# Attention units in groups of three transposes and three outputs, and four value projections in other PSUM banks

### Which function is being tuned?

```python
# h: relu(layernorm(x)), 128 nodes x 384 features of each graph; H = 12 heads of HD = 32
q = _split_heads(input_graph @ Wq + bq)
k = _split_heads(input_graph @ Wk + bk)
v = _split_heads(input_graph @ Wv + bv)
scores = jnp.einsum('bhqd,bhkd->bhqk', q, k) / jnp.sqrt(jnp.asarray(HD, input_graph.dtype))
adj_e = adj[:, None, :, :]
scores = scores + beta * adj_e
scores = jnp.where(adj_e > 0, scores, jnp.asarray(-9000000000000000.0, scores.dtype))
probs = jax.nn.softmax(scores, axis=-1)
out = jnp.einsum('bhqk,bhkd->bhqd', probs, v)
```

### What does the change do?

In units from 2 on, TensorE issues three transposes (one bank), three outputs, three transposes (the other bank) and three outputs, the last unit too. The first half's V1 and V3 go to the bank of the first three transposes, V2 to that of the other three, and the second half's V3 to a bank of the head scores; the rings and the waits for the banks follow from that. ScalarE normalizes graphs 2 and 3 of the second half after its first two read-outs instead of before them.

```diff
--- before.py
+++ after.py
@@ -66,9 +66,11 @@
 FILLS_AFTER = {0: [(1, "M0")], 1: [(1, "M1")], 2: [(1, "M3")], 3: [(1, "M4")], 4: [(1, "M5")],
                6: [(1, "V0")], 8: [(1, "V1")], 10: [(1, "V2")], 13: [(1, "V3")]}
 OUTPUTS_IN = {v + SETS: (v // SETS // GROUP, v // SETS % GROUP, v % SETS) for v in range(UNITS)}
-RINGS = [(FIRST_FILLS + FILLS_BEFORE)[bank::2] for bank in range(2)]
-RINGS[0] += [(1, "M0"), (1, "M2"), (1, "M3"), (1, "M4"), (0, "O1"), (1, "V0"), (0, "O3"), (1, "V2"), (1, "O1"), (1, "O3")]
-RINGS[1] += [(1, "M1"), (0, "O0"), (1, "M5"), (0, "O2"), (1, "V1"), (1, "O0"), (1, "V3"), (1, "O2")]
+RINGS = [FIRST_FILLS[bank::2] for bank in range(2)]
+RINGS += [[(0, "V1"), (0, "V3")], [(0, "V2")], [(1, "V3")]]
+CONTEXT_BANKS, HEAD_BANK = (2, 3), 4
+RINGS[0] += [(0, "V0"), (1, "T1"), (1, "T3"), (1, "M0"), (1, "M2"), (1, "M3"), (1, "M4"), (0, "O1"), (1, "V0"), (0, "O3"), (1, "V2"), (1, "O1"), (1, "O3")]
+RINGS[1] += [(1, "T0"), (1, "T2"), (1, "M1"), (0, "O0"), (1, "M5"), (0, "O2"), (1, "V1"), (1, "O0"), (1, "O2")]
 
 
 LAST_GRAPH = (HALVES - 1, GROUP - 1)
@@ -138,6 +140,7 @@
         conv_bank = [square_bank[0], square_bank[1], dT_bank, square_bank[1]]
         mix_bank, value_bank, score_bank = banks[2:4], [banks[i] for i in (4, 7, 2, 4)], banks[5:7]
         head_bank, probsT_bank = [banks[2], banks[3], banks[4], banks[7]], banks[5:7]
+        fill_bank = ring_bank + probsT_bank + head_bank[1:2]
 
 
         ident, upper_t, lower_t, upper = (sb(n, [P, NODES]) for n in ("ident", "upper_t", "lower_t", "upper"))
@@ -273,10 +276,10 @@
             return v // SETS // GROUP, v // SETS % GROUP, range(s * TILES, (s + 1) * TILES)
 
         def bank_nth(n, what):
-            return 0 if (n, what) in RINGS[0] else 1
+            return [(n, what) in ring for ring in RINGS].index(True)
 
         def ring_of(n, what):
-            return ring_bank[bank_nth(n, what)]
+            return fill_bank[bank_nth(n, what)]
 
         def outputs_bank(n, g, s):
 
@@ -574,10 +577,16 @@
 
             def ring_free(n, what):
 
-                ring = RINGS[bank_nth(n, what)]
-                place = ring.index((n, what))
+                bank = bank_nth(n, what)
+                place = RINGS[bank].index((n, what))
                 if place:
-                    pe.wait_ge(*leaves(*ring[place - 1]))
+                    pe.wait_ge(*leaves(*RINGS[bank][place - 1]))
+                elif bank in CONTEXT_BANKS:
+
+                    pe.wait_ge(context_ready, BILINEAR * HALVES * GROUP)
+                elif bank == HEAD_BANK:
+
+                    pe.wait_ge(heads_ready, GRAPHS * ROW_TILES)
 
             def fill(n, what):
                 t, g, ring = FIRST_A + n, int(what[1]), ring_of(n, what)
@@ -617,6 +626,8 @@
                 if c == 0 and v:
 
                     pe.wait_ge(pT_ready_dve if bank else pT_ready_act, v)
+                elif c == 0:
+                    pe.wait_ge(head_value_ready, nth(0, GROUP - 1 - bank))
                 if c == 0:
                     pe.wait_ge(head_exp_done, v * TILES + bank + 1)
                 last = pe.transpose(probsT_bank[bank][:, c * NODES:(c + 1) * NODES],
@@ -651,18 +662,14 @@
                         head_scores(v // SETS + 1)
                     for item in FILLS_AHEAD.get(v, ()):
                         fill(*item)
-                    heads = OUTPUTS_IN.get(v)
-                    beside = heads and v < UNITS - 1
-                    if beside:
-                        begin_outputs(*heads)
-                    for i in range(of_unit):
-                        transpose_prob(v, i)
-                        if beside:
-                            output(*heads, i)
-                    if heads and not beside:
-                        begin_outputs(*heads)
-                        for i in range(of_unit):
-                            output(*heads, i)
+                    for bank in range(TILES):
+                        for c in range(ROWS):
+                            transpose_prob(v, bank * ROWS + c)
+                        if v in OUTPUTS_IN:
+                            if bank == 0:
+                                begin_outputs(*OUTPUTS_IN[v])
+                            for i in range(bank * ROWS, (bank + 1) * ROWS):
+                                output(*OUTPUTS_IN[v], i)
                     for item in FILLS_AFTER.get(v, ()):
                         fill(*item)
                 for v in range(UNITS, UNITS + SETS):
@@ -844,10 +851,11 @@
                     last.then_inc(head_exp_done, 1)
 
             def attention():
-                pre_norm(FIRST_A + 1, (2, 3))
                 for g in range(GROUP):
                     take(*FILLS_BEFORE[2 * g])
                     take(*FILLS_BEFORE[2 * g + 1])
+                    if g == 0:
+                        pre_norm(FIRST_A + 1, (2, 3))
                     head_exponent(g // TILES, (g % TILES,))
                 for v in range(UNITS):
                     for item in FILLS_AHEAD.get(v, ()):
```

### What does the profiler show before the change?

How to read it: one execution, slowest core, us unless ns; L and a number is a source line. 1 busy time by engine, 2 the same in 40 slices (tenths; PEclk the granted TensorE clock), 3 DMA queues, 4 the chain that set the end, 5 groups by cost and what they waited for, 6 DMA issues and landing times.

```text
span 376.2 us, 6517 instructions; the slowest of 8 cores (372.8 to 376.2 us)
## 1 busy us (share of the span) xinstructions
PE 363.5 (97%) x2240; PEld 322.6 (86%) x2240; DVE 296.1 (79%) x974; ACT 164.7 (44%) x365; POOL 119.7 (32%) x203
## 2 busy tenths in 40 slices
PE   5899999999999999999999999999999999999996
PEld 4898898898898898897788788788788778889985
DVE  3679899899868879899678699698699975446753
ACT  2423434244260242244456313353316367668880
POOL 2300780670750790861850000000010254011121
PEclk9899999999999999999999999999999999999997
DMA  7999940101002102100020003200000000000111
GB/s 176 294 251 280 145 101 8 57 0 29 37 2 74 53 1 64 63 0 2 2 64 0 1 2 126 63 2 0 2 0 1 2 0 2 3 21 24 44 44 42
DMA packets 9616, 19.55 MB, mean 52 GB/s; under 512 B 1648, under 2 KB 6640, under 8 KB 9456
## 3 DMA queue, kind: packets, MB, share of 16 engines
q1 hardware_dynamic: 9584, 19.14, 18.9%
HBM read 17.57 MB, written 1.57 MB: 51 GB/s over the span
## 4 chain that ended last, share of the span: by engine, by line
PE 77%; DVE 14%; ACT 3%; issue 2%; DMA 2%; POOL 1%; SPq 0%; DVEq 0%
PE bank L116 18%; PE bank L118 17%; PE bank L117 17%; PE bank L639 4%; PE bank L622 3%; PE bank L360 3%; PE bank L425 3%; PE bank L424 3%; PE bank L546 3%; PE bank L398 2%; DMA raw_weights<-in_weights 2%; PE bank L610 2%; DVE hT L929 1%; DVE proj L949 1%; DVE features L937 1%
## 5 line engine op out<-in xcount | busy, mean ns | idle before, releaser
L116 PE MATMUL bank<-weights_high,hT 128*128 128x384 f32 x288 | 101.8, 353 | 3.0 <-POOL weights_low L1462 1.7
L118 PE MATMUL bank<-weights_high,hT 128*128 128x384 f32 x288 | 97.4, 338 | 0.0
L117 PE MATMUL bank<-weights_low,hT 128*128 128x384 f32 x288 | 97.0, 337 | 0.0
L116 PEld LDWEIGHTS bank<-weights_high,hT 128*128 128x128 f32 x288 | 54.6, 190 | 5.1 <-DVE hT L929 1.9
L117 PEld LDWEIGHTS bank<-weights_low,hT 128*128 128x128 f32 x288 | 54.6, 190 | 0.9
L118 PEld LDWEIGHTS bank<-weights_high,hT 128*128 128x128 f32 x288 | 54.4, 189 | 0.0
L949 DVE TENSOR_TENSOR proj<-bank,directed_bias 128x384 f32<-128x384 f32 x72 | 38.9, 550 | 10.8 <-PE bank L118 10.6
L116 PE MATMUL bank<-hT,weights_high 128*128 128x512 f32 x108 | 44.0, 407 | 0.5 <-DVE hT L929 0.5
L118 PE MATMUL bank<-hT,weights_low 128*128 128x512 f32 x108 | 42.2, 390 | 0.0
L117 PE MATMUL bank<-hT,weights_high 128*128 128x512 f32 x108 | 42.0, 389 | 0.0
L724 ACT ACTIVATE h<-h,shift,rstd 128x384 f32<-128x384 f32 x24 | 17.0, 707 | 46.6 <-POOL shift L1373 46.5
(11 more groups left out here) (127 smaller groups left out, 755.5 us busy)
## 6 DMA issues: line engine op xcount, KB each, us to landing
raw_weights<-in_weights SPq DMA_DIRECT2D x17, 576.0 KB, 5.0
out<-features SPq DMA_DIRECT2D x8, 192.0 KB, 1.9
directed_bias<-in_directed_bias SPq DMA_DIRECT2D x1, 1152.0 KB, 14.3
features<-in_x SPq DMA_DIRECT2D x4, 192.0 KB, 3.9
features<-in_x SPq DMA_DIRECT2D x1, 768.0 KB, 12.3
raw_weights<-in_weights SPq DMA_DIRECT2D x3, 192.0 KB, 7.1
directed_bias<-in_directed_bias SPq DMA_DIRECT2D x3, 192.0 KB, 8.1
directed_gamma<-in_directed_gamma SPq DMA_DIRECT2D x1, 576.0 KB, 11.6
```

Source lines behind the costliest of these rows:

```text
L116: pe.matmul(out, left[0], right[0], start=start, stop=False)
L117: pe.matmul(out, left[0], right[1], start=False, stop=False)
L118: return pe.matmul(out, left[1], right[0], start=False, stop=stop)
```

### What were the times without the change?

| what | us |
|---|---|
| median of 3 runs | 375.84 (375.78 to 377.49) |
| the profiled execution's own time | 377.94 |
| its span on the slowest core | 376.2 (the cores: 372.8 to 376.2) |
| TensorE busy | 363.5 (97% of the span) |
| VectorE busy | 296.1 (79%) |
| ScalarE busy | 164.7 (44%) |
| GpSimd busy | 119.7 (32%) |
| TensorE in the chain that ended last | 77% of the span |

### What happened to the run time?

Change in run time: -0.29%.

| | before | after |
|---|---|---|
| median of 20 runs | 375.85 us | 375.09 us |
| ratio, with its 95% interval | | 0.9971 (0.9959 to 0.9983) |
| slowest core of the profiled execution | 376.2 us | 373.5 us |
| mean granted TensorE clock, all cores | 0.9945 (20 further runs, median 376.09 us) | 0.9956 |

The ratio makes 1.09 us less, with 0.64 to 1.54 as its interval; the medians alone are 0.76 us apart. The two profiled executions stand 2.7 us apart, which is more than that: the execution of before took 377.94 us, 2.1 above its kernel's median.

A forecast was written before the change was run, and what follows sets the result against it. The prediction took TensorE to bound the kernel where the change acts. With 2.3 us off for waits, 0.1 off for the last unit and 2.1 on for groups, it forecast 375.5 us, range 373.8 to 377.4.

The forecast's parts named there:

- The value projections' waits end: Opening and last V3: new banks remove TensorE waits of 1.1 and 0.8 us, with restarts an estimated 2.3 us off.
- ScalarE's order changes nothing: ScalarE keeps the same work in another order and has idle time in the units; no time added or removed.
- The order of three and three costs 0.08 us a group, 2.1 in all: Units 2 to 14, two groups each: lost alternation hides less weight loading, 26 x 0.08, 2.1 us more on TensorE.
- The last unit gains 0.1 us: Last unit: its transposes and outputs were apart already, so groups of three gain 0.1 us.
- Earlier transposes free ScalarE, but TensorE doesn't wait for that: Units: earlier transposes of the first bank release ScalarE sooner, but TensorE doesn't wait for it; no gain counted.
- The sum, 0.3 us less: Whole kernel: 2.3 and 0.1 us off, 2.1 on, about 0.3 us less, 375.5 us.
- The way to slower: Groups keep no hiding (3.2 us), half the waits go (1.1): about 377.9 us; slower by over 0.5% given 0.12.

The follow-up runs named there:

- opening banks alone: Against the kernel with the new banks and transposes and outputs in turn: the second half's V3 stays in its ring of before; 374.46 us, ratio 0.996.

### Why was the prediction right or wrong?

The outcome, 1.09 us less (0.64 to 1.54), has one main cause: two changes of nearly the same size against each other. With the new banks for the value projections alone (transposes and outputs in turn, as before) the kernel took 373.66 us, 2.5 less than before. The new order on top of that brought it to 375.09, and with the old order put back in all units but the last it took 372.86, so the order in those units costs 2.2 us.

- *The value projections' waits end.* The prediction took 2.3 us off for the opening and the last value projection. The mechanism was right and the size was too small: 1.89 us in the opening (9.88 to 7.99 from the first head scores to the first probability transposes) and 0.79 at the last projection, 2.7 in all. The idle time listed in the profile, from which the prediction worked, begins at the modelled end of the last matmul and understated these waits. On core 7 of the kernel before, the first wait had 0.62 us idle, yet the projection started 1.17 us after the transposes ahead of it (305.61 to 306.78). Without the wait it starts 0.31 us after them. The wait cost 0.86; the two others, shown as 0.25 each, cost about 0.5 each (0.74 from the transposes to the projection, 308.48 to 309.22, against 0.25 without the wait).
- *ScalarE's order changes nothing.* Nearly right. With ScalarE's old order and the new banks for the opening, the opening took the same 7.99 us, and the units 0.14 us less. So the banks carry the opening's gain, and the later normalization costs a little: the first projection of the units waits for the transposed h of the last graph.
- *The order of three and three costs 0.08 us a group, 2.1 in all.* Right in kind, a little small. A graph has four groups and went from 6.05 us to 6.42, so a group costs 0.093, and 26 of them 2.4. Against the kernel with the new banks and the old order the loss is 2.2: there the last value projection waits 0.2 us for its new bank, which the longer units hide. The prediction's picture was that each turn from a transpose to an output hides some 0.04 us of weight loading. With all six transposes ahead of all six outputs a graph takes 6.50 us and TensorE has no idle time in front of either kind, so it is the order that costs and not a wait for a bank. The step from six turns a unit to two gives 0.046 us a turn, that from two to one some 0.04. The Trainium skill's page "TensorE: Matmul & The Clock Gate", section "LDWEIGHTS (loading the stationary operand)", gives a weight load as its columns over 1.2 in nanoseconds. By that, a load of 128 columns takes an estimated 107 ns. The trace agrees where small matmuls of one kind follow each other: 0.105 us a transpose (0.63 for six) and 0.112 a matmul of an output (1.34 us for twelve). It would mean that such runs are paced by their weight loads. In turn the trace is below that figure: a transpose and the two matmuls of an output, three loads, take 0.29 us, under 0.1 us a load, so the page's figure is no floor here and the measured one counts. That the turns hide part of the load is the reading that fits all three orders; no run here took the loads away, so the cause inside TensorE is argued, and only its cost is shown.
- *The last unit gains 0.1 us.* Too small, by a factor of four. With that unit in threes, all others in turn, and the new banks, the time from unit 14's first transpose to the end fell from 6.88 to 6.47 us, by 0.41. The prediction compared the instructions' costs only. The kernel before also held the last three transposes for VectorE's read-out of their bank, 0.38 us of idle time at the weight load, and three outputs now stand in that gap.
- *Earlier transposes free ScalarE, but TensorE doesn't wait for that.* Right: the order brought units 0 to 13 nowhere under their time in turn. A side effect that the prediction did not name: with the new order alone the wait for the last value projection fell from 0.63 us idle to 0.30, as three transposes now stand ahead of the outputs that wait for ScalarE. With the new banks that wait is gone anyway.
- *The sum, 0.3 us less.* The parts are 2.7 and 0.4 off and 2.4 on, with 0.14 on for the place of the normalization: 0.6 us less, as the stages' sum has it (64.75 to 64.17). The forecast change lies outside the measured interval of 0.64 to 1.54, while the forecast time, 375.5 us, is 0.4 from the measured one. That nearness is partly luck: the three terms (waits, groups, last unit) were too small by 0.4, 0.3 and 0.3 us, and the miss on the cost made up for one of those on the gains. What may be missing between 0.6 and 1.09, and it is no more than the interval allows, was not in the prediction at all: the granted clock in the last outputs, told below, is its likely cause.
- *The way to slower* did not come: the groups did not lose all of the hiding, and all of the waits went.

### What carries over to other kernels?

Price a wait of TensorE by the starts around it, against the same pair of starts without the wait; its listed idle time may be half of that, as it was for two of the three waits here. These transposes and outputs, short matmuls with a weight load each, were cheapest in the finest turns. Grouping them paid only where it filled a wait, as in the last unit here, so change the order there and nowhere else. When a change has two parts, read the cost of each in its own stage: here a gain of 3.1 us went with a loss of 2.4, and the total showed neither.

### What did the runs show of the hardware that was not expected?

The granted TensorE clock falls near the end on every core of the eight profiled executions, and what counts is whether the last outputs are done by then. The windows of TensorE on core 2 of the kernel before (window | its length, busy, clock, DMA share, GB/s), within the last outputs:

```profile
369.20:370.60 1.40, 1.40 (x15) 1.00 0.00 0
370.60:372.90 2.30, 2.26 (x12) 0.53 0.24 86
```

The clock there goes from 2.4 GHz to 1.2 GHz at 370.8 us, although TensorE had been busy without a break since 367.81 us, and the last six outputs took 2.27 us (370.62 to 372.89) where they take 1.34 at the full clock. On core 7 of the same execution it fell at 370.7 us too, 1.5 us after the last matmul had started, and cost nothing. In that execution the end stage was on average 0.60 us over its shortest, over the 8 cores (6.91 to 8.34 us); in the profiled execution of the changed kernel 0.24 (6.65 to 7.58).

The order of the last units goes with this. In the profiled executions of the four kernels whose last units are as before, the fall came 6.3 to 7.1 us after unit 14's first transpose (means of 8 cores), and the end stage was 0.22 to 0.60 us over its shortest. In those of the four others, the change among them, it came at 6.9 to 7.6 us, with 0.00 to 0.24 us lost. The spans of all cores in all executions compared agree: their mean fell by 2.42 us with the banks alone and by 1.69 with the opening banks alone, within 0.1 us of their stages, but by 3.11 with the last unit in threes (2.75 by the stages) and rose by only 1.31 with the order alone (1.71 by the stages). So the two kernels with the last unit in threes came out 0.4 us better than the stages at the full clock say. For the change the mean fell by 0.9 us, against executions of before from another series, and the stages say 0.58. The mean granted clock over all cores goes the same way, 0.9956 with the change, 0.9961 with the order alone and 0.9953 with the last unit in threes, against 0.9945 before, 0.9945 with the banks alone and 0.9943 with the opening banks alone; but it also counts the 3.3 us and more after the last matmul, so no lost time can be read from it.

What the kernels that lose less share is that no wait for VectorE stands within the last unit's transposes. That this wait is what brings the fall earlier was not tried by itself, and single cores of one kernel differ by 2 to 3 us in when the clock falls; it stays a likely cause.

The clock also fell once near the start, in a stage that the change doesn't touch, and this goes with the 2.7 us between the two profiled executions. A window of TensorE on core 2 of the kernel before, in which its core 3, at a clock of 1.00, ran 37 matmuls instead of 27:

```profile
11.00:17.00 6.00, 5.85 (x27) 0.72 1.01 289
```

Six of the 64 cores in the eight profiled executions show such a stretch, two of them in the kernel before and none in the changed one. They started the last layer's head scores at 306.1 us in the mean, the others at 304.8, and core 2 of the kernel before, the latest of all, at 307.2. The time of a launch is that of its slowest core, so this scatter, which no edit here touched, stands in every single execution.
